# Turning the experts' rows into the banks of gate and up instead of the down accumulators

### Which function is being tuned?

```python
def ffn(x):                                    # x: tokens x 1024
    logits = x @ gate_w                        # 8 experts
    top_val, top_id = max(logits), argmax(logits)
    xs = x * sigmoid(top_val)
    for e in range(8):                         # I = 2048
        act = silu(xs @ rt_gate[e]) * (xs @ rt_up[e])
        y[e] = act @ rt_down[e]
    routed = y[top_id]                         # each token keeps its expert
    shared = (silu(x @ sh_gate) * (x @ sh_up)) @ sh_down
    return shared + routed
```

### Which lines change?

The transposes of an expert's rows leave `ut` and `z2` and go to `S2`: tiles 0 and 1 into the lower and upper 512 columns of `S2[0]`, tile 2 into the lower 512 columns of `S2[1]`. Tiles 0 and 1 wait for all but the last product of activations of the group before, tile 2 for all of them. Tiles 0 and 1 stay ahead of the first down job; tile 2 moves behind it. The down jobs alone now alternate between `ut` and `z2`, and the first group of gate and up after a turning waits for the three copies.

```diff
+        def turned(sc):
+            return S2[sc // 2][:, (sc % 2) * 512:(sc % 2) * 512 + 512]
...
                 def gate_up(kind, k, ic):
                     q = GU0[kind, k] + ic
                     if q >= 2:
                         e.wait_ge(v_act, q - 1)
+                    if ic == 0 and (kind, k) != ("s", 0):
+                        e.wait_ge(a_t, NSC * (k + 1))
...
-                        if ic == 0:
-                            e.wait_ge(a_t, NSC * (k + 1))
...
-                def free_acc(use):
-                    if use < 2:
+                def free_acc(j):
+                    if j < 2:
                         e.wait_ge(v_rt, ROUTER_OPS)
                         e.wait_ge(a_T, 2 * NB)
-                        return
-                    kind, k, b = USES[use - 2]
-                    if kind == "t":
-                        e.wait_ge(a_t, NSC * k + b + 1)
                     else:
-                        e.wait_ge(v_j, 4 * JOB[kind, k, b] + 2)
+                        e.wait_ge(v_j, 4 * (j - 2) + 2)
...
-                def turn_rows(ex):
-                    for sc in range(NSC):
-                        use = USE["t", ex, sc]
-                        free_acc(use)
-                        e.wait_ge(v_xs, NSC * ex + sc + 1)
-                        for dc in range(DC):
-                            tr = e.transpose(
-                                acc[use % 2][:, dc * 64:(dc + 1) * 64]
-                                .bitcast(BF16),
-                                xs[sc][:, dc * 128:(dc + 1) * 128], identb[:])
-                        tr.then_inc(p_t, 1)
+                def turn_row(ex, sc):
+                    last = GU0["e", ex - 1] if ex else GU0["s", 0]
+                    e.wait_ge(v_act, last + IC - (1 if sc < 2 else 0))
+                    e.wait_ge(v_xs, NSC * ex + sc + 1)
+                    for dc in range(DC):
+                        tr = e.transpose(
+                            turned(sc)[:, dc * 64:(dc + 1) * 64].bitcast(BF16),
+                            xs[sc][:, dc * 128:(dc + 1) * 128], identb[:])
+                    tr.then_inc(p_t, 1)
...
-                turn_rows(0)
+                for sc in range(NSC):
+                    turn_row(0, sc)
                 for ex in range(E8):
...
+                    jobs = [("s", ex, b) for b in range(2) if ex in SLICED]
+                    jobs += [("e", ex, sc) for sc in range(NSC)]
                     if ex + 1 < E8:
-                        turn_rows(ex + 1)
-                    if ex in SLICED:
-                        for b in range(2):
-                            down("s", ex, b)
-                    for sc in range(NSC):
-                        down("e", ex, sc)
+                        turn_row(ex + 1, 0)
+                        turn_row(ex + 1, 1)
+                    down(*jobs[0])
+                    if ex + 1 < E8:
+                        turn_row(ex + 1, 2)
+                    for job in jobs[1:]:
+                        down(*job)
...
                 def keep_rows(ex):
...
-                               acc[use % 2][:, 0:512].bitcast(BF16)
+                               turned(sc).bitcast(BF16)
```

More of the change, by code:

```diff
@@ L62 @@
 JOBS = [("s", 0, b) for b in range(4)]
-USES = JOBS + [("t", 0, sc) for sc in range(NSC)]
 for _e in range(E8):
@@ L69 @@
     GUS.append(("e", _e))
-    if _e + 1 < E8:
-        USES += [("t", _e + 1, sc) for sc in range(NSC)]
     _js += [("e", _e, sc) for sc in range(NSC)]
     JOBS += _js
-    USES += _js
 GU0 = {k: IC * n for n, k in enumerate(GUS)}
 JOB = {k: n for n, k in enumerate(JOBS)}
-USE = {k: n for n, k in enumerate(USES)}
 def tile_of(j):
@@ L702, in gate_up @@
                         mm.then_inc(done, 1)
-                def free_acc(use):
-                    if use < 2:
+                def free_acc(j):
+                    if j < 2:
                         e.wait_ge(v_rt, ROUTER_OPS)
                         e.wait_ge(a_T, 2 * NB)
-                        return
-                    kind, k, b = USES[use - 2]
-                    if kind == "t":
-                        e.wait_ge(a_t, NSC * k + b + 1)
-                    else:
-                        e.wait_ge(v_j, 4 * JOB[kind, k, b] + 2)
-                def turn_rows(ex):
-                    for sc in range(NSC):
-                        use = USE["t", ex, sc]
-                        free_acc(use)
-                        e.wait_ge(v_xs, NSC * ex + sc + 1)
-                        for dc in range(DC):
-                            tr = e.transpose(
-                                acc[use % 2][:, dc * 64:(dc + 1) * 64]
-                                .bitcast(BF16),
-                                xs[sc][:, dc * 128:(dc + 1) * 128], identb[:])
-                        tr.then_inc(p_t, 1)
+                    else:
+                        e.wait_ge(v_j, 4 * (j - 2) + 2)
[8 more added lines that the diff above has]
+                    tr.then_inc(p_t, 1)
                 def down(kind, k, b):
                     j = JOB[kind, k, b]
-                    use = USE[kind, k, b]
-                    free_acc(use)
+                    free_acc(j)
                     if b == 0:
@@ L750, in down @@
                             mm = e.matmul(
-                                acc[use % 2][:, hf * 512:(hf + 1) * 512],
+                                acc[j % 2][:, hf * 512:(hf + 1) * 512],
                                 act[:, o:o + 128], w[:, c:c + 512],
@@ L1233, in add_y @@
                     j = JOB[kind, k, b]
-                    a = acc[USE[kind, k, b] % 2]
+                    a = acc[j % 2]
                     e.wait_ge(p_j, j + 1)
```

### What does the profiler show before the change?

How to read it: one execution, slowest core, us unless ns; L and a number is a source line. 1 busy time by engine, 2 the same in 40 slices (tenths; PEclk the granted TensorE clock), 3 DMA queues, 4 the chain that set the end, 5 groups by cost and what they waited for, 6 DMA issues and landing times.

```text
span 1531.5 us, 23814 instructions; the slowest of 8 cores (1509.1 to 1531.5 us)
## 1 busy us (share of the span) xinstructions
PE 1381.4 (90%) x8080; PEld 718.9 (47%) x8080; DVE 586.0 (38%) x974; ACT 539.5 (35%) x799; POOL 388.4 (25%) x540
## 2 busy tenths in 40 slices
PE   3298999999999888499989999999999999999996
PEld 2144333333332244244537548557567576476453
DVE  6555465667443378123122223132232232232222
ACT  0365678787777846110211102202201111111010
POOL 2254111212121246620222121220221121212131
PEclk9999999999999999799989999999999999999998
DMA  9999144433342498997969968977978988889683
GB/s 277 236 161 114 55 107 102 134 102 110 56 70 63 75 268 284 154 155 154 162 124 185 152 150 172 165 157 165 169 162 169 184 159 154 176 166 154 141 290 109
DMA packets 67426, 235.08 MB, mean 153 GB/s; under 512 B 12000, under 2 KB 12016, under 8 KB 66928
## 3 DMA queue, kind: packets, MB, share of 16 engines
q0 software_dynamic: 43088, 155.25, 56.7%
q1 hardware_dynamic: 19616, 65.73, 13.3%
q10 hardware_dynamic: 4608, 12.58, 2.6%
HBM read 327.88 MB, written 46.19 MB: 244 GB/s over the span
## 4 chain that ended last, share of the span: by engine, by line
PE 76%; DMA 10%; ACT 4%; issue 3%; DVE 3%; POOL 1%; another core or an unknown queue 1%; ACTq 0%; SPq 0%; DVEq 0%; POOLq 0%
PE S L697 35%; PE ut L750 10%; PE z L750 8%; PE ut L506 7%; PE S L565 5%; PE z L589 5%; PE S L524 3%; PE z L594 3%; DMA wf<-wmod 3%; DMA xw<-x 3%; ACT PT L885 2%; DMA y<-XR,il_s 1%; DMA wqk<-wqk 1%; DMA ring<-wrt 1%
## 5 line engine op out<-in xcount | busy, mean ns | idle before, releaser
L931 ACT ACTIVATE sil<-S 128x384 f32<-128x384 f32 (+2 forms) x240 | 109.3, 456 | 701.5 <-PE S L697 685.7
L697 PE MATMUL S<-XgT,ring 128*128 128x384 bf16 x2048 | 337.2, 328 | 6.7 <-DVE act L1227 4.8
L1227 DVE TENSOR_TENSOR act<-sil,S 128x384 bf16<-128x384 f32 (+2 forms) x240 | 122.2, 510 | 432.1 <-PE S L697 404.9
L697 PEld LDWEIGHTS S<-XgT,ring 128*128 128x128 bf16 x2048 | 201.1, 98 | 141.1 <-issue 10.8
L697 PE MATMUL S<-Hb,shw 128*128 128x256 bf16 (+1 forms) x1792 | 229.3, 290 | 13.9 <-DVE act L1227 13.8
L885 ACT ACTIVATE PT<-S 128x1024 bf16<-128x1024 f32 x224 | 212.4, 1029 | 41.5 <-PE S L565 41.1
L697 PEld LDWEIGHTS S<-Hb,shw 128*128 128x128 bf16 x1792 | 175.6, 98 | 67.4 <-issue 21.5
L320 POOL DMA_DIRECT2D ring<-wrt x168 | 90.0, 538 | 414.4 <-PE S L697 341.3
L1342 POOL TENSOR_SCALAR_AFFINE_SELECT PT<-PT 128x256 bf16<-128x256 bf16 x128 | 69.1, 549 | 255.6 <-ACT PT L885 204.2
L565 PE MATMUL S<-Qb,Kb 64*128 64x512 bf16 (+3 forms) x640 | 114.5, 352 | 14.7 <-ACT PT L885 12.2
L506 PE MATMUL ut<-Hb,wqk 128*128 128x512 bf16 x512 | 120.2, 379 | 2.2 <-DMA wqk<-wqk 2.2
(11 more groups left out here) (114 smaller groups left out, 1293.0 us busy)
## 6 DMA issues: line engine op xcount, KB each, us to landing
ring<-wrt POOLq DMA_DIRECT2D x168, 512.0 KB, 12.8
wm<-wmod SPq DMA_DIRECT2D x32, 512.0 KB, 5.0
wbf<-wrt POOLq DMA_DIRECT2D x24, 512.0 KB, 9.6
shw<-wsh POOLq DMA_DIRECT2D x24, 512.0 KB, 11.6
ring<-wbf POOLq DMA_DIRECT2D x24, 512.0 KB, 6.9
wf<-wmod SPq DMA_DIRECT2D x16, 512.0 KB, 11.3
xt<-x ACTq DMA_DIRECT2D x16, 512.0 KB, 21.8
xw<-x SPq DMA_DIRECT2D x16, 512.0 KB, 5.8
```

Source lines behind the costliest of these rows:

```text
L697: mm = e.matmul(out, w[:, m * 1024 + dc * 128: m * 1024 + (dc + 1) * 128], rhs, start=(dc == 0), stop=(dc == DC - 1), skip_group_check=True)
L931: e.activation(sil[q % 2][:, 0:n], S2[q % 2][:, 0:n], AF.Silu).then_inc(a_sl, 1)
L1227: e.tensor_mul(act[:, a0 + ic * n:a0 + (ic + 1) * n], sil[q % 2][:, 0:n], S2[q % 2][:, 512:512 + n]).then_inc(v_act, 1)
```

### How fast was the old version?

| what | value |
|---|---|
| time, median of 3 runs | 1529.32 us (1525.97 to 1529.61) |
| profiled execution, its own time | 1533.06 us |
| its span on the slowest core (core 5) | 1531.5 us |
| spans of the 8 cores | 1509.1 to 1531.5 us |
| TensorE products (PE), busy | 1381.4 us, 90% of the span |
| VectorE (DVE), busy | 586.0 us, 38% |
| ScalarE (ACT), busy | 539.5 us, 35% |
| GpSimd (POOL), busy | 388.4 us, 25% |
| PE, share of the chain that ended last | 76% |
| mean granted TensorE clock, core 5 | 0.978 |

### What did the forecast say?

TensorE was taken to set the pace in the expert stage. Six boundaries at 1.5 us (9 us) plus about 1 us ahead of expert 0 gave 1529.3 - 10 = 1519 us, stated as 1520, range 1514 to 1527 us.

### What happened to the run time?

New time over old: 0.9942, so faster.

The kernel became faster by 0.6%: median 1521.18 us against 1528.97 us, 17 executions each. The ratio is 0.9942, with a 95% interval of 0.9924 to 0.996; of 1529 us that is 8.9 us, between 6.1 and 11.6. Executions in which one die ran disturbed are left out of the ratio.

A forecast was written before the change was run, and what follows sets the result against it.

The forecast's parts named there:

- The size at one boundary: Between gate-and-up and down jobs: first job about 2.0 us earlier, third tile costing some 0.5 us behind it, net 1.5 us.
- One reason in it: At a boundary, the first down job still needs VectorE's last activation, finished at 1418.62 us, so starts near 1418.8 us.
- The term ahead of expert 0: Before expert 0's first product: the 1.3 us wait for VectorE's bank use goes, three copies remain; gain about 1 us.
- expert 0's own boundary: Down job after expert 0's gate-and-up already waits for weights (3.7 us in three times), which come no sooner; nothing counted.
- The strongest way to the slower side: Expert 0's third row fetch lands late; TensorE's 4.8 us stall grows by 12 us or so, near 1532 us; slower 0.06.

### Why was the prediction right?

The time came out at 1521.18 us, where 1520 us was forecast with a range of 1514 to 1527 us. The main cause of the gain is that the transposes of the next expert's rows no longer share the two accumulators of the down jobs. These three transposes, the turning, stand at the boundary between an expert's gate-and-up products and its down jobs. Before, with three tiles in two accumulators, TensorE waited at each boundary for ScalarE to copy the first tile (0.9 us) and again, ahead of the first job, for the second copy (0.4 to 0.6 us). The time from one expert's turning to the next fell from 107.18 to 105.54 us; six such boundaries make 9.8 us, and the measured gain is 8.9 us with an interval of 6.1 to 11.6 us.

The size at one boundary was right. Forecast was a first job 2.0 us earlier and 0.5 us for the third tile behind it; measured were 2.10 us (2.99 to 0.89) and 0.45 us. The bank is what pays, not the order: with the banks changed and all three tiles ahead of the job the period was 105.72 us; with the order changed and the banks left it was 108.14 us and the time 1.0025 of before (0.9998 to 1.0051).

One reason in it was wrong, and its number held by luck. The prediction held the job back until VectorE's last activation. For experts 1 to 6 the first job belongs to the shared slice, whose activations are long done: with all three tiles moved behind the job, it started at 1405.83 us, and VectorE began that last activation only at 1406.10 us. The 0.89 us are the sixteen transposes alone (0.45 us for eight). They happen to end when that activation does: the job was forecast 1.0 us after the first transpose, and that hid the error. The same mistake, made again when the tiles were moved behind the job, forecast a period of 106.4 us; it measured 105.54 us.

The term ahead of expert 0 (the first turning), a gain of about 1 us, was mis-sized, and its sign depends on the core. It hangs on `y`, the sum in DRAM: VectorE reads the down jobs out of their accumulators and adds them to tiles of it, one job after another, so while it waits for a tile the next job's accumulator stays full. Where the tiles of `y` are loaded early, on one die, the way from the first transpose to expert 0's first product fell from 4.65 us (728.75 - 724.10, core 5 before) to 3.80 us (726.88 - 723.08, core 4 after), much as forecast. On the four cores of the other die (the late cores) VectorE is waiting for a tile of `y`. There TensorE's old wait in the transposes (4.5 to 6.4 us on the four cores) turned into a wait in the first products (1.5 to 12.9 us), since VectorE, which TensorE waits for in both places, was itself waiting for that tile. On three of the four cores the load of that tile became slower, because the three gathers for the next expert are issued as soon as the tiles are transposed, now ahead of the load: from issue to VectorE's addition it took 5.6 to 13.5 us, before 4.7 to 6.2 us (on core 3 712.70 to 726.21 us, before 718.93 to 723.92 us). With only two of those gathers held back it took 5.2 to 6.3 us, and the time from the first to the second turning on the late cores, 54.1 us before and 57.2 us in the changed kernel, was 53.6 us (53.7 us with the whole first turning put back). What these waits cost the kernel's time stays open: the ratios of the changed kernel (0.9942), of that with two gathers held back (0.9932) and of that with the first turning put back (0.9924) have intervals that overlap, and in the changed kernel's profiled execution the slowest core was one of the other die.

At expert 0's own boundary the prediction counted nothing, because the job waits for weights there. In the mean that was right: the way from the first transpose to the second job is 15.9 us before and 15.9 us after over the eight cores, and on core 4 15.61 us (772.17 to 787.78) and 15.57 us (771.52 to 787.09). On single cores it changed by between -2.4 and +5.3 us: it fell by 0.3 to 2.4 us on the four late cores, and rose on two of the others (2.2 and 5.3 us).

The strongest way to the slower side was a late fetch of rows for expert 0's third tile, which would delay that tile's store, the next gather behind it and so TensorE. It did not occur. The fetch did go out one job later (1.50 us of issue at 788.08 us, where TensorE's turning released it), but on core 4 VectorE's addition to it did not wait, GpSimd waited 21.36 us for the store, where it was 22.70 us (on core 5, the slowest before), and the stall of TensorE on activations averaged 2.3 us over the eight cores, against 2.6 us before.

### What carries over to other kernels?

When tiles are only passing through PSUM, give them banks whose owner is between two stages, and count each buffer's reader: three tiles in two buffers cost two copies' waits at every boundary, and a reordering inside the same buffers only moves the wait. A place ahead of or behind a job is then free if none of the work there waits. The Trainium skill's "PSUM — Partial Sum Buffer", section "PSUM bank collisions raise a hardware error", asks that the engines' accesses be guarded by bank, not by address; the layout here keeps to it, with a tile in each 512-column half. In the trace ScalarE's copy of the first half starts at 1392.88 us, while TensorE's transposes into the other still run (until 1393.24 us), and no added time shows: two copies took 1.93 us and a lone one 1.01 us. No run here shows what a shared bank would do.

Ask also what an earlier release starts on the DMA queues: work off the critical path that is issued a few microseconds sooner can push back the one load that an engine is waiting for (here from 5.0 us to 13.5 us on the worst core).

### What was not expected of the hardware?

A load of 512 KB issued behind three gathers, with weights loading too, was used 5.6 to 13.5 us after its issue on the four late cores, and 4.7 to 6.2 us after it in the kernel before, where two of the gathers came behind the load. Holding back two gathers alone took VectorE's wait on the late cores from between 5.0 and 14.9 us to between 6.4 and 6.9 us. Why one late core was spared (5.6 us) and another waited 13.5 us, the runs do not show. Which die is late is not the same in all profiles (cores 0 to 3 in the kernel before and the changed one, cores 4 to 7 in all five experiments); why one is, these runs do not show either.
